# Layer norms of a four-layer decoder: the inverse standard deviation moves from ScalarE and VectorE to Pool

### Which function is being tuned?

```python
def _layernorm(x, axis=-1, eps=1e-05):
    m = jnp.mean(x, axis=axis, keepdims=True)
    v = jnp.var(x, axis=axis, keepdims=True)
    return (x - m) / jnp.sqrt(v + eps)
...
    x = _layernorm(x + _L0_attn_ref(x, ...), axis=-1)
    x = _layernorm(x + _L0_xattn_ref(ctx_1024, x, ...), axis=-1)
    x = _layernorm(x + _L0_ffn_ref(x, ...), axis=-1)
...
            # inside the expert layer of the third decoder layer, four times
            xhat = xc * jax.lax.rsqrt((xc * xc).mean(axis=-1, keepdims=True) + EPS)
```

### Which lines change?

The variance plus eps is raised to the power -0.5 by one Pool `tensor_tensor` on 128x4, against a constant tile; VectorE then scales without a reciprocal of its own. ACT's Sqrt and the two `preload` calls of the stage are gone, so that in this stage ACT only copies. `preload` in the routing stages stays; where an Exp follows another table, the compiler puts the load in.

```diff
@@ -198,6 +198,7 @@
...
+    minus_half = sb("minus_half", [P, QT])
...
@@ -311,6 +312,7 @@
...
+            pool.memset(minus_half[:, :], -0.5)
...
@@ -370,25 +372,35 @@
 
 
 
-        y_done, res_done, std_in, std_out, x_done, xt_done, hat_done, hat_turned, stored = (
-            signals(n) for n in ("y_done", "res_done", "std_in", "std_out", "x_done", "xt_done", "hat_done",
+        y_done, res_done, aggr_done, rstd_done, x_done, xt_done, hat_done, hat_turned, stored = (
+            signals(n) for n in ("y_done", "res_done", "aggr_done", "rstd_done", "x_done", "xt_done", "hat_done",
                                  "hat_turned", "stored"))
+        first_hat = 2 if terms is not None and norm else 0
+        n_norms = first_hat + (2 if hat is not None else 0)
         step_sig = signals("dve_step")
-        x_norm = terms is not None and norm
         HV = [slice(hf * QT, (hf + 1) * QT) for hf in range(2)]
-        hat_std = 2 if x_norm else 0
 
         with nc.Block() as block:
-            if bias is not None or keep:
+            if bias is not None or keep or n_norms:
                 @block.gpsimd
                 def _(pool):
+                    def inverse_std(n):
+                        half = HV[n % 2]
+                        pool.wait_ge(*aggr_done.at(n + 1))
+                        pool.tensor_tensor(rstd[:, half], rstd[:, half], minus_half[:, :], ALU.pow
+                                           ).then_inc(*rstd_done.up())
+
                     for hf in range(2 if bias is not None else 0):
                         pool.tensor_tensor(res_tok[:, HV[hf], :], x_tok[:, HV[hf], :],
                                            bias.unsqueeze(1).broadcast_to([P, QT, D]), ALU.add
                                            ).then_inc(*res_done.up())
+                    for n in range(first_hat):
+                        inverse_std(n)
                     for hf in range(2 if keep else 0):
                         pool.wait_ge(*x_done.at(hf + 1))
                         pool.tensor_copy(x_keep[:, HV[hf], :], x_tok[:, HV[hf], :])
+                    for n in range(first_hat, n_norms):
+                        inverse_std(n)
 
             @block.tensor
             def _(pe):
@@ -428,9 +440,8 @@
                         ins = dve.bn_aggr(moments[:, t, :], stats[:, t, :])
                     step(ins)
                     dve.tensor_scalar(rstd[:, HV[hf]], moments[:, HV[hf], 1], EPS, None, ALU.add
-                                      ).then_inc(*std_in.up())
-                    dve.wait_ge(*std_out.at(n + 1))
-                    step(dve.reciprocal(rstd[:, HV[hf]], rstd[:, HV[hf]]))
+                                      ).then_inc(*aggr_done.up())
+                    dve.wait_ge(*rstd_done.at(n + 1))
                     for t in range(hf * QT, (hf + 1) * QT):
                         ins = dve.tensor_scalar(dest[:, t, :], source[:, t, :], moments[:, t, 0:1], rstd[:, t:t + 1],
                                                 ALU.subtract, ALU.mult)
@@ -461,14 +472,10 @@
                 for hf in range(2 if hat is not None else 0):
                     if terms is not None:
                         dve.wait_ge(*x_done.at(hf + 1))
-                    layer_norm(x_tok, sum_tok, hf, hat_std + hf).then_inc(*hat_done.up())
+                    layer_norm(x_tok, sum_tok, hf, first_hat + hf).then_inc(*hat_done.up())
 
             @block.scalar
             def _(act):
-                def root(hf, n):
-                    act.wait_ge(*std_in.at(n + 1))
-                    act.activation(rstd[:, HV[hf]], rstd[:, HV[hf]], ACT.Sqrt).then_inc(*std_out.up())
-
                 def copy_x(hf):
                     act.wait_ge(*xt_done.at(hf + 1))
                     act.copy(x_feat[:, hf * HF:(hf + 1) * HF], bank[:, 2 + hf, :])
@@ -484,18 +491,10 @@
                     else:
                         act.copy(o, bank[:, 4 + hf, :])
 
-                preload(act, ACT.Sqrt)
                 for hf in range(2):
-                    if x_norm:
-                        root(hf, hf)
-                    if hf == 1 and hat is None and not store:
-                        preload(act, ACT.Exp)
                     if terms is not None and not store:
                         copy_x(hf)
                 for hf in range(2 if hat is not None else 0):
-                    root(hf, hat_std + hf)
-                    if hf == 1:
-                        preload(act, ACT.Exp)
                     copy_hat(hf)
 
             if store:
```

### What does the profiler show before the change?

How to read it: one execution, slowest core, us unless ns; L and a number is a source line. 1 busy time by engine, 2 the same in 40 slices (tenths; PEclk the granted TensorE clock), 3 DMA queues, 4 the chain that set the end, 5 groups by cost and what they waited for, 6 DMA issues and landing times. The chain is left out here.

```text
span 1932.0 us, 20771 instructions
## 1 busy us (share of the span) xinstructions
PE 1533.5 (79%) x6779; PEld 981.2 (51%) x6779; DVE 1240.5 (64%) x2558; ACT 909.6 (47%) x1617; POOL 541.3 (28%) x410
## 2 busy tenths in 40 slices
PE   3887599986988888887954997978696967699767
PEld 2443477762444444456842554766474755344433
DVE  4664699983677777745555554746676967666344
ACT  2665477772333333332322563435565756266422
POOL 2221233310233333322222231314243422422110
PEclk8899599995999999997756897968887978699769
DMA  6000111101222232200012000002010100200000
GB/s 199 17 1 1 66 35 43 34 1 39 60 67 67 67 72 67 67 20 4 1 44 49 17 1 7 1 4 73 11 44 12 33 1 1 66 1 1 1 1 11
DMA packets 28560, 63.09 MB, mean 33 GB/s; under 512 B 6667, under 2 KB 9125, under 8 KB 27941
## 3 DMA queue, kind: packets, MB, share of 16 engines
q1 hardware_dynamic: 28021, 60.59, 11.6%
q10 hardware_dynamic: 432, 1.18, 0.3%
HBM read 26.62 MB, written 0.52 MB: 14 GB/s over the span
## 5 line engine op out<-in xcount | busy, mean ns | idle before, releaser
L1153 DVE TENSOR_REDUCE neg_max<-bank 128x1 f32<-128x512 f32 (+3 forms) x384 | 215.5, 617 | 142.7 <-PE bank L1056 89.8
L1217 ACT ACTIVATE probs<-bank 128x512 f32<-128x512 f32 (+3 forms) x384 | 192.4, 544 | 116.4 <-PE bank L1087 76.0
L1730 PE MATMUL bank<-operands,KS 128*128 128x512 f32 x768 | 224.5, 402 | 12.7 <-DVE operands L1770 12.6
L1770 DVE TENSOR_TENSOR operands<-att_feat,operands 128x512 fp32r<-128x512 f32 x256 | 223.8, 874 | 0.4
L1780 DVE TENSOR_TENSOR att_feat<-att_feat,bank 128x512 f32<-128x512 f32 x256 | 175.3, 685 | 50.5 <-ACT att_feat L1754 40.6
L1713 PE MATMUL bank<-QM,KS 128*128 128x512 f32 x512 | 206.6, 407 | 0.0
L1056 PE MATMUL bank<-KS,QM 96*128 96x512 f32 (+3 forms) x384 | 161.9, 472 | 43.4 <-ACT KS L1207 36.4
L1039 POOL TENSOR_SCALAR KS<-att_feat,consts 96x512 fp32r<-96x512 f32 x72 | 111.3, 1560 | 295.8 <-PE bank L1087 152.1
L1730 PEld LDWEIGHTS bank<-operands,KS 128*128 128x128 f32 x768 | 140.4, 188 | 57.7 <-DVE operands L1770 29.0
L1087 PE MATMUL bank<-QM,KS 128*128 128x512 f32 (+3 forms) x384 | 148.0, 419 | 24.3 <-ACT QM L1198 22.1
L1742 ACT CAST operands<-att_feat 128x512 fp32r<-128x512 f32 x256 | 156.8, 612 | 9.4 <-DVE att_feat L1780 9.4
(11 more groups left out here) (299 smaller groups left out, 2878.5 us busy)
## 6 DMA issues: line engine op xcount, KB each, us to landing
probs<-in_experts SPq DMA_DIRECT2D x32, 512.0 KB, 3.4
KS<-operands SPq DMA_DIRECT2D x96, 128.0 KB, 2.4
att_feat<-operands SPq DMA_DIRECT2D x63, 128.0 KB, 2.9
sel<-operands SPq DMA_DIRECT2D x48, 128.0 KB, 2.4
QM<-operands SPq DMA_DIRECT2D x24, 128.0 KB, 2.4
gate_parts<-operands SPq DMA_DIRECT2D x24, 128.0 KB, 2.4
weights<-in_weights SPq DMA_DIRECT2D x1, 2560.0 KB, 16.4
weights<-in_weights SPq DMA_DIRECT2D x1, 1992.0 KB, 8.1
```

What stands on the lines that cost most here:

```text
L1153: ins = dve.tensor_reduce(o, bank[:, MX_BANKS[n % NX], 0:keys], X_AXIS, ALU.max, negate=True)
L1217: act.activation(probs[:, kt % 2, j, lo:S], bank[:, ST_BANKS[m % NS], lo:S], ACT.Exp, scale=scale).then_inc(*exp_done.up())
L1730: ins = pe.matmul(bank[:, 6 + hf, :], weight_part(n, w)[:, fs], h_part[:, m % 4, x, :].bitcast(F32R), start=False, stop=(n == first + expe ...
L1770: dve.tensor_tensor(h_part[:, i % 4, 1, :].bitcast(F32R), h_buf[:, i % 3, :], h_part[:, i % 4, 0, :], ALU.subtract).then_inc(*lo_ok.up())
```

### How fast was the old version?

| what | value |
|---|---|
| median of 3 runs | 1942.28 us |
| lowest and highest | 1933.68 and 1947.76 us |
| span of the profiled execution | 1932.0 us (no other time is recorded for that execution) |
| mean granted TensorE clock, as a share of full speed | 0.857 |
| PE busy | 1533.5 us (79%) |
| DVE busy | 1240.5 us (64%) |
| ACT busy | 909.6 us (47%) |
| Pool busy | 541.3 us (28%) |

### Faster or slower?

New time over old: 1.0065, so slower.

| | before | changed |
|---|---|---|
| median, lowest to highest, 19 runs each | 1939.46 us, 1932.28 to 1953.37 | 1950.72 us, 1943.66 to 1967.40 |
| ratio to before | | 1.0065, 95% interval 1.0043 to 1.0087 |
| profiled execution, its time and its span | span 1932.0 us | 1951.08 us, span 1949.2 us |
| mean granted TensorE clock there | 0.857 | 0.858 |
| ACT busy | 909.6 us | 863.8 us |

The kernel became 0.65% slower, 12.6 us by the ratio (0.0065 x 1939.46). It lies inside the forecast range and within 1%, but the forecast sum was +2.4 us.

The account below looks back on a forecast made before the run. VectorE's chain in the 36 norms was taken to bound the kernel where the change acts. Norms +2.5 us, less 1.6 for copies, plus 1.5 for exposed table loads, gave +2.4 us: 1944 us, between 1930 and 1966.

Parts of the forecast that it names:

- forecast range: Whole kernel: predicted time 1944 us, between 1930 and 1966 us.
- within 1%: Whole kernel: time stays within 1% of before, chance 0.73; faster by over 1% 0.07, slower by over 1% 0.20.
- forecast sum: Whole kernel: norms +2.5 us, copies -1.6 us, exposed table loads 1.5 us; together +2.4 us, about 0.1%.
- The chain is the path: 36 layer norms: statistics, inverse deviation and scaling form one VectorE chain, and TensorE waits for its end.
- The power's price: Each of 36 norms: Pool power 0.45 us plus 0.1 us handovers, 0.55 against 0.48; +2.5 us in all.
- strongest rival: 36 norms: a power of about 1.2 us adds 30 us, near 1978 us with loads exposed; no chance of its own.
- The copies on ACT: Six norm stages: second root no longer stands behind an ACT copy, saving 6 x 0.26 = 1.6 us.
- The tables: 31 preloads of 1.28 us go, little comes back; loads before five Exps cost 1.5 us, 6.4 if exposed everywhere.

### Why the forecast of no change held although its sum was wrong

**The main cause.** The kernel is 0.65% slower because Pool's power on 128x4 values takes 1.01 us and stands in the chain of each of the 36 norms. From the end of the eps addition to the start of the scaling the trace shows 1.13 us, where root, reciprocal and their handovers took 0.48. With an addition on a tile of the same shape in place of the power, the Pool instruction took 0.20 us, the stretch 0.32 us, and the 16 norm stages 200.9 us, against 229.4 with the power and 207.9 before the change.

**The chain is the path: right.** The prediction said that the 36 norms bound the stages they are in. A second power in each norm lengthened the norm stages by 33.7 us where 36 further powers took 36.3 us.

**The power's price: wrong, and the step that failed.** The prediction took 0.45 us for the power, scaling up from 0.19 us for plain arithmetic, and 0.1 us for the handovers. The arithmetic was right (0.20 us measured for the addition) and so were the handovers (0.08 and 0.04 us); the power took 1.01 us. The term was forecast as 36 x 0.07 = +2.5 us; with the measured 1.13 us against 0.48 it is 36 x 0.65 = +23.4 us. The prediction had set a power of 1.2 us aside as its strongest rival; the truth lay much nearer to that than to its own figure. The power took 812 ns more than the addition on these four columns (medians of 1012 and 200 ns); how that grows with the columns no run shows.

**The copies on ACT: right in kind, somewhat small.** The prediction took off 1.6 us for six second halves whose root had stood behind a copy on ACT. In the trace of the kernel before, seven of the 36 stretches from the eps addition to the scaling took 0.74 to 0.93 us in place of 0.48, which makes about 2.2 us. All 36 together went from 19.6 to 40.8 us, +21.2, and the norm stages grew by 21.5.

**The tables: right that little comes back.** The prediction counted 1.5 us, without working it out, for loads exposed ahead of five Exps. In three routing stages the load began 5.6 us before its Exp, and these stages kept their length. One load filled a wait of ACT for TensorE that had been 1.31 us before, and one, in the last self-attention stage, stood exposed and made its Exp 1.4 us later. With only the preloads taken out of the kernel before (and a copy for the root), where the compiler put in the same five, the ratio was 1.0003 (0.9976 to 1.0029). The Trainium skill, in "ScalarE: Activation LUTs", section "Step-by-step: what each stage is for", says that the compiler places the load right before the activation that needs it; the trace agrees as to order, and shows beside it that in the routing stages the wait for the data, 4.32 us, stood behind the load and not ahead of it. In "What ACT_TABLE_LOAD costs" it gives about 1283 ns for the load; all loads here took 1283.

**Why +21.5 us in the norm stages became +12.6 in the time.** In the two profiled executions the stages without the change were 4.2 us shorter in sum, which leaves 17.3 us between these executions. The first cross-attention stage took 107.9 us at a granted TensorE clock of 0.67 before and 93.6 us at 0.77 after, with the same instructions and the same busy time of VectorE, ACT and Pool. The rest lost 10.1 us of that again, among them the third layer's self-attention (133.7 to 137.1 us, at 0.90 and 0.87) and cross-attention (89.9 to 93.3 us, at 0.82 and 0.79). No trace shows what lies between 17.3 and 12.6 us. The profiled execution of the kernel before, with a span of 1932.0 us, was probably among its fastest (its 19 executions took 1932.3 to 1953.4 us, and a time lies about 1.8 us above its span), and that of the changed kernel took about its median; that this is the remainder is argued and not measured.

The length of the first cross-attention stage does not follow that of the norms. With a second power in every norm, so longer norms, it took 89.4 us; with the addition in place of the power, so shorter norms, 90.0; with the power only in the one norm stage ahead of it and all else as before, 89.9; and with only the preloads taken out, so norms as before, 107.9. The kernel with the one power was faster than before, at 0.9943 (0.9913 to 0.9973), although its norm stages took as long in sum (207.8 against 207.9 us). With root and reciprocal back in that one norm stage and the power in the other 15, the ratio was 1.0157 (1.0104 to 1.0211), but besides the longer norms the profile shows the loss in a self-attention stage (147.4 us against 133.7) and the cross-attention stage at 94.5 us. So the windows show that the length of stages that the change does not touch goes with the granted clock; why the clock comes out as it does in a given kernel is not explained. The executions of one kernel scatter with it too: the changed kernel took 1943.7 to 1951.1 us in the 11 executions with a mean clock of 0.856 or more, and 1956.7 to 1967.4 us in the 8 at 0.853 or less; the kernel with the one power took 1919.1 to 1925.1 us in the 6 at 0.861 or more, and 1933.2 to 1942.0 us in the 4 at 0.857 or less.

The forecast of "within 1%" thus held by luck, and not for its reason. By the norms alone the change costs 21.5 us, 1.1%, which is on the other side of that bound.

### What carries over to other kernels?

A small instruction's time on Pool depends on its operation: 128x4 took 0.20 us as an addition and 1.01 us as a power, so an unmeasured operation in a chain deserves a range as wide as its rival's price, or one run of its own. In such a chain, moving work to an idle engine pays only if its latency there, handovers included, is below what it replaces: Pool was busy for 28% of the span before, and the move still cost 21.5 us in the norm stages. And where TensorE's clock shifts between its two levels, read a change off the stages that it touches: here the untouched stages took from 1708.3 to 1732.1 us in sum from one kernel to another.

### What did the runs show of the hardware that was not expected?

- Pool's power: 1007 to 1038 ns on 128x4, in 36 of 36. VectorE to Pool and back cost 0.08 and 0.04 us in the last stage.
- The compiler's own table load ran when ACT reached it. In the routing stages that was 5.6 us ahead of the Exp that needed it, so a preload by hand hid nothing more; in the last self-attention stage, where ACT had not waited, it made the Exp 1.4 us later.
- One stage with the same 466 matmuls took between 89.4 and 107.9 us at granted clocks from 0.84 to 0.67, and another with 840 between 133.6 and 147.4 us at 0.90 to 0.80, in kernels that differ in neither stage. In the traces of the two kernels the granted clock is half or full speed at every moment. TensorE's clock has two levels, 1.2 and 2.4 GHz; the Trainium skill names them in "TensorE: Matmul & The Clock Gate", section "Wait — 56ns, not 53.3ns?". A granted clock of 0.67 in a stage means by them that about two thirds of it (2 x 0.33) ran at the lower level, and 0.84 about one third.
